# A routed MLP's tile pipeline: rounding on POOL and PSUM copies on DVE in every second group of tiles

## The chip, the cores and the metric

The kernel runs on one core of one Trainium2 chip. The metric is device microseconds from launch to end, as a median of several runs. The profile is one further execution; its span runs from the first to the last instruction. Engines: PE (matmul), DVE (vector), ACT (scalar), POOL (GpSimd), SP (which issues most DMAs here).

## The reference

```python
x = x + moe(cond(x, ids))             # cond: FFN with low-rank expert corrections
x = x + fourier(mix(x, types))        # mix: two shared nets and one typed net

def activation_quant(x):
    scale = 127.0 / clip(max(abs(x), -1), 1e-5)
    return clip(round(x * scale), -128, 127) / scale
def bitlinear(x, w):                  # values: quantized rows times ternary weights
    return activation_quant(rmsnorm(x, 1e-8)) @ weight_quant(w).T
def bit_mlp(x, gate_w, down_w):
    gate, y = split(bitlinear(x, gate_w), 2)
    return bitlinear(silu(gate) * y, down_w)
moe = shared bit_mlp(x) + sum over top-2 of 8 experts (capacity 320) of weight * bit_mlp_e(x)
```

The shapes are 2048 tokens of 256 features; a bit_mlp has 512 hidden features. What is changed lies inside `bit_mlp`: between `silu(gate) * y` and the second `bitlinear`, and in the layout change ahead of the first.

## The kernel before

Three stages follow each other: the first FFN with its quantization and the router, then the tile pipeline that does all `bit_mlp`s, then the typed nets with the Fourier product.

The tile pipeline has MT = 36 tiles of 128 rows: 4 shared ones, 20 of experts (five tiles for each pair of experts, the middle one **mixed**, with 64 rows of either), and 12 shared ones. A tile g passes these steps, each on one engine:

- `q_turn` (PE): two transposes of the quantized rows into PSUM bank QT, the only one for this.
- `q_copy` (ACT, L1030): the turned rows from PSUM to `q_t`; for a mixed tile two half copies to `q_ta` and `q_tb`.
- `gate_up` (PE, L717): the gate and value products into two pairs of banks.
- `silu` (ACT, L1019): from PSUM to `g_sb`, a single buffer.
- `gate_times` (DVE): product into `hf` (L1394), then the row's maximum (L1396).
- `square` (ACT, L1046): the row's sum of squares.
- `chain` (POOL, L1712 to L1723): for a **group** of four tiles seven small operations that give the rounding factor (column 6 of `mst`) and the factor of the result.
- `rounded` (DVE, L1400): `hf * factor + 1.5 * 2^23`, in place.
- `h_turn` (PE, L727), `h_copy` (ACT, L1041): transposes of `hf`, and their copy to `h_t`.
- `down3` (PE, L736): the down product into the single bank DN.
- `result` (DVE, L1409 and L1412): the scaled product to `xs` or, for experts, to `ys`, which SP stores to `y_d`.

Each engine runs one written-out loop `for i in range(MT + OUT)`, and in iteration i does the step of tile i - lag: lags are 0 for `q_turn` and `q_copy`, FLIP = 2 for `gate_up`, `silu`, `gate_times` and `square`, CUT = 8 for `rounded`, TURN = 9 for `h_turn` and `h_copy`, DOWN = 10 for `down3`, OUT = 11 for `result`. Inside an iteration the order is: PE h_turn, gate_up, q_turn, down3; ACT silu, q_copy, h_copy, square; DVE result, rounded, gate_times. In iterations 1, 3, 5 and 7 ACT also casts stage-three weights (`s_high`, L1009) and DVE subtracts them (`s_low`, L1378); in 2, 4 and 6 DVE clips the last shared weights (`w_clip`, L1152 and L1154).

POOL's order in the pipeline is: 11 gathers of expert rows (L1688, indirect DMAs), then for each group k: `expert_scales(k)` (L1693, k < 4), `chain(k)`, and after chain(0) four and after chain(1) five more gathers. Ahead of chain(8), the last, it waits until all expert results are stored and issues the first four gathers of stage three (`gather_rows(0, 0)`, L1732); behind it come the other four. `combine` (DVE, iterations 39, 40, 43, 44) adds the gathered rows up for the first turn of stage three.

`hold` on POOL and `wait_ge` elsewhere are semaphore waits. `mch` counts chain operations, `hq1` rounded tiles, `q_tp` and `q_tc` turned and copied rows, `gu` gate products, `inv_ok` that the routing's row list `inv` is written.

Of the kernel before, what the change touches and what calls it, by code (L numbers as in the profile page):

```python
# [28 lines left out]
ALU = mybir.AluOpType  # L29
# [6 lines left out]
B, S, D = 8, 256, 256  # L36
N = B * S
F = 1024
KD, KF = D // P, F // P
# [15 lines left out]
HALF = CAP - MID * P  # L55
# [6 lines left out]
ROUND = 1.5 * 2.0 ** 23  # L62
# [4 lines left out]
HS = 8  # L67
GROUP = 4
QS = 3


def need(eng, sem, value):

    if not (isinstance(value, int) and value <= 0):
        eng.wait_ge(sem, value)


def build(nc, a):
    ctx = ExitStack()
    with ctx:  # L80
        _program(nc, a, ctx)


def _program(nc, a, ctx):
# [126 lines left out]
    q_t = r3.put("q_t", [P, QS, KD, P], BF16)  # L211
    q_ta = r3.put("q_ta", [P, KD, P], BF16)
    q_tb = r3.put("q_tb", [P, KD, P], BF16)
    g_sb = r3.put("g_sb", [P, I], F32)
    hf = r3.put("hf", [P, HS, I], F32)
# [5 lines left out]
    mst = r3.put("mst", [P, 9, MT], F32)  # L221
# [28 lines left out]
    bank_b = [b[:, :].bitcast(BF16) for b in bank]  # L250
# [7 lines left out]
    def sem(name):  # L258
        return ctx.enter_context(nc.semaphore(name))
# [2 lines left out]
        w1l w2h w2l m1 m1e m2 mh ml a_sp b0_sp b1_sp w2_sp b2_sp w_abs w_mm w_rd w_thr w_cmp w_out low_ps lowh lowl  # L262
        h_ps hh hl l2_ps low2s low2t_ps low2h low2l c_ps c_done csq camax cch cq1 cq2 ct_ps ct_sb lg_ps lg_sb
        route r_sub r_exp cnt_rd r_ps r_inv oh_ok oh_used built2 tsc rows_ok q_tp q_tc gu msg silu hmul hsq hmax
        mch hq1 h_tp h_tc dn y_ok s_hi s_lo gix comb xb rows_in xt_ps x4h x4l hp inv_ok h4h h4l l2d ne_a
        ne_d thi tsp g1_ps gh_ok gt_ok g2_ps gch gexp pool_held sync_held zh zl f_ps f_ok o_out g1_in bias_in""".split()
    q = namedtuple("Signals", names)(*[sem(n) for n in names])
    w_in = [[sem(f"w_in{k}{c}") for c in range(WC)] for k in range(2)]
# [14 lines left out]
    QT, GB, YB, HT, DN, RB = 7, (0, 2), (1, 3), (4, 6), 5, 6  # L283
# [18 lines left out]
    FLIP, CUT, TURN, DOWN, OUT = 2, 8, 9, 10, 11  # L302

    def tile_of(g):

        if g < NF:
            return "shared", 0, g
        if g < NE:
            return "expert", (g - NF) // TE, (g - NF) % TE
        return "shared", 0, g - ST  # L310

    def expert(g):
        return NF <= g < NE
# [4 lines left out]

    def mixed(g):
        return expert(g) and (g - NF) % TE == MID  # L320

    def late(i, lag):

        return i - lag if 0 <= i - lag < MT else None
# [176 lines left out]
    def _(pe):  # L501
# [217 lines left out]
            last.then_inc(q.gu, 1)  # L719

        def h_turn(g):
            pe.wait_ge(q.hq1, g + 1)
            need(pe, q.h_tc, g - 1)
            if g == 1:
                pe.wait_ge(q.inv_ok, 1)
            for k in range(KI):
                last = nc.tensor.transpose(bank[HT[g % 2]][:, k * P:(k + 1) * P], hf[:, g % HS, k * P:(k + 1) * P], id_f[:, :])  # L727
            last.then_inc(q.h_tp, 1)
# [128 lines left out]
    def _(act):  # L857
# [148 lines left out]
        def s_high(i, k):  # L1006

            act.wait_ge(s_in[k], 16 * i)
            cp(sw[:, ds(i - 1, 1), 0, k, :].rearrange("p a f -> p (a f)"), raw[k][:, :]).then_inc(q.s_hi, 1)  # L1009
# [37 lines left out]

        for i in range(MT + OUT):
            for lag, work in ((FLIP, silu), (0, q_copy), (TURN, h_copy), (FLIP, square)):
                if late(i, lag) is not None:  # L1050
                    work(late(i, lag))
            if i in SPLIT_AT:
                c = SPLIT_AT.index(i)
                s_high(c // 2 + 1, c % 2)


# [69 lines left out]
    def _(v):  # L1126
        ts, tt, stt, red = (nc.vector.tensor_scalar, nc.vector.tensor_tensor, nc.vector.scalar_tensor_tensor,
                            nc.vector.tensor_reduce)
# [17 lines left out]
        def w_clip(n, c, odd):  # L1146

            cs = slice(c * F, (c + 1) * F)
            k = c // KD
            if c == 0:  # L1150
                v.wait_ge(q.w_thr, 2 * (n + 1))
            ts(w_dst(n)[:, cs], w_raws[odd][:, cs], -2.0, wthr[:, k:k + 1], ALU.mult, ALU.is_lt).then_inc(q.w_cmp, 1)  # L1152
            v.wait_ge(q.w_cmp, WC * n + c + 1)
            stt(w_dst(n)[:, cs], w_raws[odd][:, cs], wthr[:, 2 + k:3 + k], w_dst(n)[:, cs], ALU.is_lt, ALU.subtract).then_inc(q.w_out, 1)  # L1154
# [167 lines left out]
        src, d = 0, 1  # L1322
        while d < NT:
# [3 lines left out]
            src, d = 1 - src, 2 * d  # L1327
# [47 lines left out]
        def s_low(i, k):  # L1375
            v.wait_ge(q.s_hi, 2 * (i - 1) + k + 1)
            hi, lo = (sw[:, ds(i - 1, 1), c, k, :].rearrange("p a f -> p (a f)") for c in range(2))
            tt(lo, raw[k][:, :], hi.bitcast(F32), ALU.subtract).then_inc(q.s_lo, 1)  # L1378


        def combine(p, j):

            t = TP * p + j
            v.wait_ge(gath[j], 32 * (p + 1))
            gat = gat_of(p)
            row = flat(xs[:, ds(t, 1), :])
            stt(row, gat[:, 2 * j, :], flat(wts[:, 0:1, ds(t, 1)]), row, ALU.mult, ALU.add).then_inc(q.comb, 1)
            v.wait_ge(q.comb, 2 * t + 1)
            stt(gat[:, 2 * j, :], gat[:, 2 * j + 1, :], flat(wts[:, 1:2, ds(t, 1)]), row, ALU.mult, ALU.add).then_inc(q.comb, 1)  # L1389
# [8 lines left out]
        def rounded(g):  # L1398
            v.wait_ge(q.mch, 7 * (g // GROUP) + 6)
            ts(hf[:, g % HS, :], hf[:, g % HS, :], mst[:, 6, g:g + 1], ROUND, ALU.mult, ALU.add).then_inc(q.hq1, 1)  # L1400

        def result(g):
            v.wait_ge(q.dn, g + 1)
            v.wait_ge(q.mch, 7 * (g // GROUP) + 7)
            kind, i, j = tile_of(g)
            if kind == "shared":
                if g == 0:
                    v.wait_ge(q.xs_in, 16)
                stt(xs[:, j, :], bank[DN][:, 0:D], mst[:, 8, g:g + 1], xs[:, j, :], ALU.mult, ALU.add).then_inc(q.y_ok, 1)  # L1409
            else:  # L1410
                need(v, y_out[j], 16 * i)
                ts(ys[:, j, :], bank[DN][:, 0:D], mst[:, 8, g:g + 1], None, ALU.mult).then_inc(q.y_ok, 1)  # L1412

        for i in range(MT + OUT):
            for lag, work in ((OUT, result), (CUT, rounded), (FLIP, gate_times)):
                if late(i, lag) is not None:
                    work(late(i, lag))
            if i in SPLIT_AT:
                c = SPLIT_AT.index(i)
                s_low(c // 2 + 1, c % 2)  # L1420
            if i in CLIP_AT:
                w_clip(E, CLIP_AT.index(i), 0)
            if i in COMBINE_AT:
                combine(0, COMBINE_AT.index(i))
# [119 lines left out]
    def _(g):  # L1544
        ts, tt, copy = nc.gpsimd.tensor_scalar, nc.gpsimd.tensor_tensor, nc.gpsimd.tensor_copy

        def hold(sem, value):


            need(g, sem, value)  # L1550
            if not isinstance(value, int):
                g.sem_inc(q.pool_held, 1)
# [123 lines left out]
        for rows, h, js in ((slice(0, P), 0, slice(0, MID)), (slice(0, P), 1, slice(MID + 1, TE)),  # L1676
                            (slice(0, HALF), 0, slice(MID, MID + 1)), (slice(HALF, P), 1, slice(MID, MID + 1))):
            n = js.stop - js.start
# [20 lines left out]
        def chain(k):  # L1699

            n = 7 * k
            first = GROUP * k
            t = slice(first, first + GROUP)
            ssq, amax, var, r, m, rm, a_, am, od = (mst[:, c, t] for c in (0, 1, 3, 4, 5, 7, 6, 3, 8))

            def four(c):
                return c.broadcast_to([P, GROUP])

            down_scale = tscale[:, first - NF:first - NF + GROUP, 1] if expert(first) else four(wscale[:, 0, 1:2])
            hold(q.hsq, first + GROUP)  # L1710
            hold(q.hmax, first + GROUP)
            ts(var, ssq, 1.0 / I, 1e-8, ALU.mult, ALU.add).then_inc(q.mch, 1)  # L1712
            hold(q.mch, n + 1)
            tt(r, var, four(MHALF), ALU.pow).then_inc(q.mch, 1)
            hold(q.mch, n + 2)
            tt(am, amax, r, ALU.mult).then_inc(q.mch, 1)
            hold(q.mch, n + 3)
            ts(m, am, 1e-5, 1.0 / 127.0, ALU.max, ALU.mult).then_inc(q.mch, 1)
            hold(q.mch, n + 4)
            tt(rm, m, four(MONE), ALU.pow).then_inc(q.mch, 1)  # L1720
            hold(q.mch, n + 5)
            tt(a_, r, rm, ALU.mult).then_inc(q.mch, 1)
            tt(od, m, down_scale, ALU.mult).then_inc(q.mch, 1)  # L1723

        def gather_rows(p, part=None):

            if part != 1:
                hold(q.xt_ps, KD * p)
                copy(gidx[:, :].rearrange("p (j k) -> p k j", k=2), slots[:, :, ds(TP * p, TP)]).then_inc(q.gix, 1)
                hold(q.gix, p + 1)  # L1730
            for n in range(2 * TP) if part is None else range(part * TP, part * TP + TP):
                g.indirect_dma_start(gat_of(p)[:, n, :], None, y_d, bass.IndirectOffsetOnAxis(ap=gidx[:, n:n + 1], axis=0)).then_inc(gath[n // 2], 16)  # L1732
# [88 lines left out]
```

## Time and profile before

| what | value |
|---|---|
| median of 3 runs | 626.42 us (625.12 to 629.93) |
| profiled execution | 627.31 us |
| its span | 625.6 us, 9833 instructions |
| PE busy | 549.1 us (88%) |
| DVE busy | 386.4 us (62%) |
| ACT busy | 286.2 us (46%) |
| POOL busy | 174.5 us (28%) |
| mean granted TensorE clock | 0.934 |

Busy time is that of executing instructions; waits on semaphores are not in it. The profiled execution has 1.7 us outside its span. In the rows below a line number is that of the code above. In a timeline, the bracket behind an instruction is the time that its engine stood idle before it and what ended that; PE's durations are modelled.

### The profile page before, as it was taken

Reading aid. Unit: us, or ns where it says so; the run is one execution under the profiler, and the core shown is the slowest. Engines: PE = TensorE matmul, PEld = TensorE weight load, DVE = VectorE, ACT = ScalarE, POOL = GpSimd, SP = SyncE. Lnnn points to the kernel's source line nnn. Section 1 sums busy time; section 2 is a strip of 40 time slices with the busy share of each in tenths; the row PEclk is TensorE's granted clock in tenths of the full one; section 3 lists DMA queues with packets and bytes.
Section 4 is the critical chain, followed back from the end, with each engine's and each line's share of the span. In section 5 each row is a group of like instructions: output and inputs, shape, how many; then the busy total and the mean of one; then the engine's idle time right before and its main releaser. Section 6 shows DMA issues by size and latency. Waiting matters only on the chain.

```text
span 625.6 us, 9833 instructions
## 1 busy us (share of the span) xinstructions
PE 549.1 (88%) x3262; PEld 461.2 (74%) x3262; DVE 386.4 (62%) x655; ACT 286.2 (46%) x591; POOL 174.5 (28%) x247
## 2 busy tenths in 40 slices
PE   2799999998746688886798999999999999999983
PEld 2588898987632255564586898889987899878982
DVE  2357978885787788898654723745258453583314
ACT  2446656555415598896443423532245222451210
POOL 4373728140606772438600050001400010000000
PEclk9789999999586599999998998999999999999986
DMA  7833454435152311111362312312224020330001
GB/s 168 299 101 103 144 152 143 117 102 154 66 202 81 117 32 52 51 59 52 95 213 97 134 46 90 102 34 102 55 80 134 0 101 0 102 102 17 18 1 34
DMA packets 31756, 58.67 MB, mean 94 GB/s; under 512 B 7907, under 2 KB 19269, under 8 KB 31717
## 3 DMA queue, kind: packets, MB, share of 16 engines
q1 hardware_dynamic: 27988, 50.66, 25.4%
q0 software_dynamic: 2368, 5.91, 3.8%
q10 hardware_dynamic: 1360, 1.61, 0.9%
q8 instruction: 21, 0.34, 0.2%
q14 instruction: 19, 0.15, 0.1%
HBM read 52.39 MB, written 5.78 MB: 93 GB/s over the span
## 4 chain that ended last, share of the span: by engine, by line
PE 68%; DVE 15%; issue 6%; ACT 4%; POOL 3%; DMA 1%; SPq 1%; DVEq 0%; ACTq 0%; POOLq 0%
PE bank L796 22%; PE bank L768 15%; PE bank L775 7%; PE bank L613 6%; PE bank L563 3%; PE bank L717 3%; DVE hf L1394 2%; PE bank L823 2%; PE bank L806 2%; PE bank L736 2%; ACT g_sb L1019 1%; DVE wq L1152 1%; PE bank L727 1%; DVE wq L1154 1%; SPq L358 1%
## 5 line engine op out<-in xcount | busy, mean ns | idle before, releaser
L1500 DVE SCALAR_TENSOR_TENSOR ring_lo<-bank,ring_hi 128x512 fp32r<-128x512 f32 x96 | 66.1, 690 | 121.9 <-ACT ring_hi L1095 121.7
L1095 ACT ACTIVATE ring_hi<-bank 128x512 fp32r<-128x512 f32 x96 | 57.2, 598 | 160.6 <-PE bank L768 95.0
L796 PE MATMUL bank<-ring_hi,sw 128*128 128x512 f32 x256 | 91.2, 397 | 2.7 <-DVE nets L1439 2.3
L768 PE MATMUL bank<-x_hi,sw 128*128 128x512 f32 x256 | 91.4, 403 | 1.6 <-DVE x_lo L1430 1.6
L796 PEld LDWEIGHTS bank<-ring_hi,sw 128*128 128x128 f32 x256 | 48.6, 190 | 15.9 <-issue 5.1
L768 PEld LDWEIGHTS bank<-x_hi,sw 128*128 128x128 f32 x256 | 49.0, 192 | 13.0 <-DVE x_lo L1430 1.8
L1757 POOL TENSOR_TENSOR xs<-gat,bias_b 128x1024 f32 (+1 forms) x3 | 7.3, 2428 | 158.9 <-DVE gat L1389 158.9
L768 PE MATMUL bank<-x_lo,sw 128*128 128x512 f32 x128 | 51.4, 401 | 0.0
L796 PE MATMUL bank<-ring_lo,sw 128*128 128x512 f32 x128 | 50.8, 397 | 0.0
L1494 DVE TENSOR_TENSOR tw_lo<-raw,tw_hi 128x1024 fp32r<-128x1024 f32 x32 | 39.1, 1223 | 8.8 <-ACT tw_hi L1089 8.4
L613 PE MATMUL bank<-w_hi,h_hi 128*128 128x288 f32 x128 | 39.3, 307 | 1.3 <-issue 1.3
L563 PE MATMUL bank<-x_hi,w_hi 128*128 128x512 f32 x64 | 28.8, 450 | 11.4 <-DVE w_lo L1170 10.4
L613 PE MATMUL bank<-w_hi,h_lo 128*128 128x288 f32 x128 | 38.5, 300 | 0.0
L613 PE MATMUL bank<-w_lo,h_hi 128*128 128x288 f32 x128 | 38.4, 300 | 0.0
L796 PE MATMUL bank<-ring_hi,tw_lo 128*128 128x256 f32 x128 | 36.2, 283 | 0.0
L796 PE MATMUL bank<-ring_hi,tw_hi 128*128 128x256 f32 x128 | 36.1, 282 | 0.0
L775 PE MATMUL bank<-x_hi,tw_hi 128*128 128x256 f32 x128 | 36.1, 282 | 0.0
L796 PE MATMUL bank<-ring_lo,tw_hi 128*128 128x256 f32 x128 | 36.0, 281 | 0.0
L775 PE MATMUL bank<-x_lo,tw_hi 128*128 128x256 f32 x128 | 35.7, 279 | 0.0
L775 PE MATMUL bank<-x_hi,tw_lo 128*128 128x256 f32 x128 | 35.7, 279 | 0.0
L1089 ACT CAST tw_hi<-raw 128x1024 fp32r<-128x1024 f32 x32 | 33.4, 1045 | 1.8 <-DMA raw<-in_wi 1.8
L1204 DVE SCALAR_TENSOR_TENSOR h_lo<-bank,h_hi 128x512 fp32r<-128x512 f32 x32 | 21.9, 688 | 19.8 <-ACT h_hi L902 19.8
(266 smaller groups left out, 1429.4 us busy)
## 6 DMA issues: line engine op xcount, KB each, us to landing
raw<-in_wi SPq DMA_DIRECT2D x16, 512.0 KB, 3.3
raw<-in_wo SPq DMA_DIRECT2D x16, 512.0 KB, 3.5
w_raw<-in_gT SPq DMA_DIRECT2D x10, 512.0 KB, 4.1
w_odd<-in_gT SPq DMA_DIRECT2D x8, 512.0 KB, 3.7
raw<-in_sw SPq DMA_DIRECT2D x8, 512.0 KB, 4.0
w_raw<-in_dT SPq DMA_DIRECT2D x5, 512.0 KB, 3.3
y_d<-ys SPq DMA_DIRECT2D x20, 128.0 KB, 1.7
w_odd<-in_dT SPq DMA_DIRECT2D x4, 512.0 KB, 4.0
```

The costliest lines, as they stand in the source:

```text
L563: mm(bank[UB[f]][:, :], w[:, k, fs], x[:, k, :], start=n == 0, stop=False, skip_group_check=True)
L613: last = mm(bank[OB[j]][:, 0:UP], h[:, f, j * P:(j + 1) * P], w[:, f, c0:c0 + UP], start=f == 0 and n == 0, stop=False, skip_group_check=True)
L717: last = mm(bank[out_bank][:, :], lhs, w[:, k * 2 * I + c0:k * 2 * I + c0 + I], start=n == 0, stop=n == len(seq) - 1)
L736: last = mm(bank[DN][:, 0:D], lhs, w[:, GW + k * D:GW + (k + 1) * D], start=n == 0, stop=n == len(seq) - 1)
L768: last = mm(out[:, :], w[:, k, fs], x[:, k, :], start=m == 0, stop=m == len(seq) - 1)
L775: last = mm(out[:, b * S:(b + 1) * S], w[:, k, fs], x[:, k, b * S:(b + 1) * S], start=b == 0 and m == 0, stop=m == len(seq) - 1, skip_grou ...
L796: last = mm(bank[AC[m]][:, cs], w[:, f, ms], x[:, cs], start=f == 0 and t == 0 and b != 1, stop=f == KF - 1 and t == 2, skip_group_check=True)
L1089: cp(split_dst(tw1, tw2, *CHUNKS[c], 0), raw[c % 2][:, :]).then_inc(q.thi, 1)
L1095: fn(ring[st % 3][0][:, :], bank[HB[st % 3]][:, :], ACT.Relu).then_inc(q.h4h, 1)
L1204: stt(h_lo[:, f, :], bank[UB[f]][:, :], 0.0, h_hi[:, f, :].bitcast(F32), ALU.max, ALU.subtract).then_inc(q.hl, 1)
L1494: tt(lo, raw[c % 2][:, :], hi.bitcast(F32), ALU.subtract).then_inc(q.tsp, 1)
L1500: stt(lo[:, :], bank[HB[st % 3]][:, :], 0.0, hi[:, :].bitcast(F32), ALU.max, ALU.subtract).then_inc(q.h4l, 1)
```

## The change

POOL takes over `rounded` in odd groups (tiles 4 to 7, 12 to 15, 20 to 23, 28 to 31), directly behind the chain of the group and counted on a new semaphore `hq2`. In the same groups DVE takes over `q_copy` from ACT; it stands in DVE's iteration where `rounded` of the other groups stands. `h_turn` waits for the counter that belongs to the tile. ACT gets one more wait, on `inv_ok`, ahead of its weight casts.

```diff
+    def by_pool(g):
+        return g // GROUP % 2 == 1
+    def rounded_by(g, pool):
+        return sum(1 for n in range(g + 1) if by_pool(n) == pool)
...
         def h_turn(g):
-            pe.wait_ge(q.hq1, g + 1)
+            if by_pool(g):
+                pe.wait_ge(q.hq2, rounded_by(g, True))
+            else:
+                pe.wait_ge(q.hq1, rounded_by(g, False))
...
 # ACT
             for lag, work in ((FLIP, silu), (0, q_copy), (TURN, h_copy), (FLIP, square)):
-                if late(i, lag) is not None:
-                    work(late(i, lag))
+                g = late(i, lag)
+                if g is not None and not (work == q_copy and by_pool(g)):
+                    work(g)
             if i in SPLIT_AT:
                 c = SPLIT_AT.index(i)
+                act.wait_ge(q.inv_ok, 1)
                 s_high(c // 2 + 1, c % 2)
...
 # DVE
+        def q_copy(g):
+            v.wait_ge(q.q_tp, g + 1)
+            need(v, q.gu, g - QS + 1)
+            src = bank_b[QT][:, 0:D]
+            if mixed(g):
+                src = src.rearrange("p (k c) -> p k c", k=KD)
+                nc.vector.tensor_copy(q_ta[:, :, 0:HALF], src[:, :, 0:HALF])
+                nc.vector.tensor_copy(q_tb[:, :, HALF:], src[:, :, HALF:]).then_inc(q.q_tc, 1)
+            else:
+                nc.vector.tensor_copy(q_t[:, g % QS, :, :].rearrange("p k c -> p (k c)"), src).then_inc(q.q_tc, 1)
...
-            for lag, work in ((OUT, result), (CUT, rounded), (FLIP, gate_times)):
-                if late(i, lag) is not None:
-                    work(late(i, lag))
+            for lag, work in ((OUT, result), (CUT, rounded), (0, q_copy), (FLIP, gate_times)):
+                g = late(i, lag)
+                if g is not None and (work in (result, gate_times) or by_pool(g) == (work == q_copy)):
+                    work(g)
...
 # POOL, at the end of chain(k)
             tt(od, m, down_scale, ALU.mult).then_inc(q.mch, 1)
+            if by_pool(first):
+                hold(q.mch, n + 6)
+                for g_ in range(first, first + GROUP):
+                    ts(hf[:, g_ % HS, :], hf[:, g_ % HS, :], mst[:, 6, g_:g_ + 1], ROUND, ALU.mult, ALU.add).then_inc(q.hq2, 1)
```

## Rows read from the trace of the kernel before

**Rows 1.** The page, part 4: shares of the chain that ended last.

```profile
PE 68%; DVE 15%; issue 6%; ACT 4%; POOL 3%; DMA 1%; SPq 1%; DVEq 0%; ACTq 0%; POOLq 0%
```

**Rows 2.** Stretches: us, busy us (x) of PE, PEld, DVE, ACT, POOL; clock; DMA; GB/s.

```profile
190.00:220.00 30.00, 20.02 (x69) 7.94 (x68) 21.87 (x27) 18.27 (x39) 22.45 (x24) 0.58 0.34 103
220.00:281.00 61.00, 53.19 (x376) 35.73 (x374) 54.47 (x100) 54.83 (x133) 26.18 (x51) 1.00 0.15 49
```

**Rows 3.** Chain of work inside the pipeline: start us, us, what.

```profile
275.15 0.70 ACT g_sb L1019
275.88 0.76 DVE hf L1394
...
277.26 0.48 DVE ys L1412
...
277.88 0.60 PE bank L736 x4
278.48 0.44 PE bank L727 x4
278.92 0.88 PE bank L717 x4
279.82 0.70 ACT g_sb L1019
```

**Rows 4.** Groups by line: out<-in, shapes, count | busy us, mean ns | idle before.

```profile
L1439 DVE COPY nets<-bank 128x512 f32<-128x512 f32 x12 | 8.3, 688 | 8.6 <-PE bank L796 8.3
...
L1030 ACT COPY q_t<-bank 128x256 bf16<-128x256 bf16 x32 | 11.6, 364 | 9.7 <-PE bank L705 9.7
...
L1592 POOL TENSOR_TENSOR b_st<-b_raw,b_st 32x512 fp32r<-32x512 f32 x4 | 5.1, 1271 | 0.5 <-POOL b_st L1589 0.4
...
L1183 DVE COPY logits<-bank 128x8 f32 (+1 forms) x16 | 2.5, 156 | 1.4 <-PE bank L536 1.4
...
L1589 POOL CAST b_st<-b_raw 96x512 fp32r<-96x512 f32 x4 | 2.4, 608 | 5.5 <-PE bank L549 5.5
```

**Rows 5.** Timeline, ACT and DVE in iteration 5: start us, us, engine, line.

```profile
203.25 0.36 ACT L1030 COPY q_t<-bank 128x256 bf16<-128x256 bf16 x1
203.44 1.28 DVE L1154 SCALAR_TENSOR_TENSOR wq<-w_raw,wthr,wq 128x1024 bf16<-128x1024 f32 x1
...
204.64 0.74 DVE L1394 SCALAR_TENSOR_TENSOR hf<-bank,mst,g_sb 128x512 f32<-128x512 f32 x1
205.42 0.63 ACT L1046 ACTIVATE m_junk<-hf 128x512 bf16<-128x512 f32 x1 [1.80 <-DVE hf L1394]
...
207.11 1.23 DVE L1378 TENSOR_TENSOR sw<-raw,sw 128x1024 fp32r<-128x1024 f32 x1 [1.00 <-ACT sw L1009]
```

**Rows 6.** Timeline, POOL from chain(1) to chain(2), and DVE's round of tile 8.

```profile
224.70 1.09 POOL L1688 DMA_INDIRECT xg<-q_d,inv  x1 [0.15 <-issue]
...
231.13 0.40 POOL L1712 TENSOR_SCALAR mst<-mst 128x4 f32<-128x4 f32 x1
...
234.61 0.20 POOL L1722 TENSOR_TENSOR mst<-mst 128x4 f32<-128x4 f32 x1
...
235.66 0.48 DVE L1400 TENSOR_SCALAR hf<-hf,mst 128x512 f32<-128x512 f32 x1
```

**Rows 7.** Timeline, POOL from chain(7) to chain(8), ACT's last square, DVE's round.

```profile
283.10 0.20 POOL L1723 TENSOR_TENSOR mst<-mst,wscale 128x4 f32<-128x4 f32 x1
...
287.88 0.94 POOL L1732 DMA_INDIRECT gat_first<-y_d,gidx  x1 [0.30 <-issue]
...
288.84 0.19 ACT L1046 ACTIVATION_READ_ACCUMULATOR m_junk<-hf 128x1 f32 x1
...
289.16 0.19 POOL L1712 TENSOR_SCALAR mst<-mst 128x4 f32<-128x4 f32 x1 [0.33 <-ACT m_junk L1046]
...
293.16 0.49 DVE L1400 TENSOR_SCALAR hf<-hf,mst 128x512 f32<-128x512 f32 x1 [0.80 <-POOL mst L1722]
```

**Rows 8.** DVE's rounds by line: count, ns min/median/max, first and last start.

```profile
L1400 DVE TENSOR_SCALAR hf<-hf,mst x36: 475/478/706, 215.2 to 297.4; 128x512 f32<-128x512 f32 x36
```

More of the change, by code:

```diff
@@ L264, in _program @@
         route r_sub r_exp cnt_rd r_ps r_inv oh_ok oh_used built2 tsc rows_ok q_tp q_tc gu msg silu hmul hsq hmax
-        mch hq1 h_tp h_tc dn y_ok s_hi s_lo gix comb xb rows_in xt_ps x4h x4l hp inv_ok h4h h4l l2d ne_a
+        mch hq1 hq2 h_tp h_tc dn y_ok s_hi s_lo gix comb xb rows_in xt_ps x4h x4l hp inv_ok h4h h4l l2d ne_a
         ne_d thi tsp g1_ps gh_ok gt_ok g2_ps gch gexp pool_held sync_held zh zl f_ps f_ok o_out g1_in bias_in""".split()
```

## The prediction

> **What bounds the kernel now.** I read the page's chain of work first, then the stretches, then the chain inside the tile pipeline, then the rows of the two operations that move, and last POOL's own order. [rows 1] says that PE carries 68% of the chain that ends last; the change touches none of PE's work, so it can matter only in the tile pipeline, between about 190 and 300 us, and only through what PE waits for there. [rows 2] splits that pipeline: up to 220 us PE runs at a granted clock of 0.58 and DVE is the busiest of the three engines that carry the tiles (21.87 of 30 us, with weight clips and splits in between); from 220 to 281 us the clock is 1.00 and ACT (54.83 of 61 us), DVE (54.47) and PE (53.19) are nearly level, with POOL at 26.18. So it looks as if DVE and ACT were full and POOL had room. [rows 3] says something else: it is the chain through two tiles, and it closes on itself. From one silu at 275.15 to the one two tiles on at 279.82 are 4.67 us: silu 0.73 to the start of the gate product, gate product, maximum and result 1.38 to the result's start (277.26), then 0.62 to the down product, which may overwrite the only DN bank once the result has left it, 0.60, the turn 0.44, the gate matmuls 0.90, and silu again. Neither `q_copy` nor `rounded` is a link of it. Between two such silus there is another whose loop is as long, so a tile costs 2.33 us, and the engines are full only in the sense that each loop's links lie in the other loop's gaps.
>
> **The change part by part.** Sixteen of 36 tiles are in odd groups (1, 3, 5, 7).
>
> *Rounds leave DVE.* Sixteen tensor_scalars at a median of 478 ns [rows 8] go, 7.6 us of DVE. As rounded(g) is no link of [rows 3], I credit nothing; between zero and all of it, the row of the loop decides.
>
> *q_copy moves from ACT to DVE.* ACT gives up 14 plain copies at 364 ns [rows 4], 5.1 us, and two mixed pairs. On DVE the copy reads 256 bf16 columns of PSUM, which no row shows. Two DVE copies out of PSUM bound it: 8 columns took 156 ns and 512 took 688 (so 1.06 ns a column), which makes 256 columns 0.42 us at one column a step, and 0.29 if 16-bit columns go at two. In the queue the next instruction starts some 0.08 us before the end of the one in front (in [rows 5] the clip of 203.44 ends at 204.72 and the gate product starts at 204.64), so I count 0.21 to 0.34 a plain copy and 0.3 to 0.4 a mixed pair. In steady state it stands where the round stood, after the result and before the gate product, and is shorter than the round's 0.48. What it newly waits for is q_turn(g), which PE does right behind the gate matmuls that also release silu; behind it in DVE's queue stands the gate product, which waits 0.73 us for silu anyway. 0.1 for the wake and 0.34 fit in that, so 0. Were that cover gone, each of 12 steady copies would cost its 0.21 to 0.34.
>
> In the first iterations that cover is gone. [rows 5] shows iteration 5: DVE goes from one instruction to the next, ACT does q_copy at 203.25 and then idles 1.80 us until DVE's gate product of 204.64 is done, then squares and casts weights, and DVE waits 1.00 us for that cast. So ACT's q_copy was free and every DVE instruction is on the path. q_copy(4) to q_copy(7) come in exactly here: three plain and the mixed tile 6, 0.95 to 1.4 us. I take **E = 1.1**. The rounds that would pay for it are not there yet.
>
> *POOL rounds behind its chain.* POOL has no 128x512 tensor_scalar in this trace. Nearest rows [rows 4]: a cast of 512 columns with one input took 608 ns, a tensor_tensor of 512 columns with two inputs 1271. A tensor_scalar reads one tensor, so it stands with the cast, with two ALU steps more; I take 0.65 each in the queue, **R = 2.6** for four, and keep 2.2 (the cast, less the queue's overlap) and 5.1. The rounds themselves come in time: the chain of a group ends before DVE's first round of it (234.81 against 235.66 in [rows 6]), and PE takes one turn every 2.33 us while POOL makes one in 0.65. What counts is what stands behind them on POOL. In groups 3 and 5 that is only the next chain, and POOL has 35 of 61 us free there [rows 2]: 0.
>
> In group 1 it is five gathers, expert_scales(2) and chain(2). [rows 6]: the gathers begin at 224.70, right after chain(1), whose place the rounds now take; chain(2) starts at 231.13, and its factor is ready at 234.61 + 0.20 = 234.81. DVE rounds tile 8 at 235.66. The slack is 0.85 and POOL had no idle time in between, so chain(2) comes R late and DVE's round of tile 8, in order ahead of the gate product of tile 14, stalls for **A** = 2.6 - 0.85 = **1.75**. The silu of tile 14 needs expert_scales(2), which POOL does ahead of chain(2), 3.7 us before that factor, and is in time. The five gathers' rows are read by expert_scales(3), a group later. The late gate product delays its silu's successor by the loop of [rows 3], which has no slack to give it back.
>
> In group 7 it is gather_rows(0, 0), four gathers, and then chain(8), the last. [rows 7]: chain(7) ends at 283.30, the gathers follow, and chain(8) starts at 289.16, 0.13 after the square it needs (288.84 + 0.19 = 289.03); the gathers ended at 288.82. So only 0.34 of the delay is covered by the wait for the square, less the 0.1 of waking: **B** = 2.6 - 0.25 = **2.35**. Next late is DVE's round of tile 32, which waited for this chain already (0.80 us idle at 293.16), POOL's last four gathers, and the combine that needs them: all of it the path to the second half of the kernel.
>
> *The new wait of ACT on inv_ok* stands before the first weight cast. DVE raises it by one copy of 20 columns before its first tile work, and ACT has two q_copies to do first. If that cover were gone it would cost that copy, near the 156 ns of the 8 columns in [rows 4]. I take 0.
>
> **The sum.** E 1.1 + A 1.75 + B 2.35 = 5.2 us. The profiled execution took 627.31 us (span 625.6 and 1.7 around it), so it would become 632.5; it lies 0.9 above the median of 626.42, and against that the forecast is **631.6 us**, 0.8% slower.
>
> *One rule beside it.* The Trainium skill, GPSIMD Engine Reference, section 3.1, gives a best case of 1.8 cycles an element for a tight loop on this engine and 769 ns for 512 elements; as an estimate by that page R would be 3.1 and the sum 6.1. The cast's 608 ns in [rows 4] is quicker than that, and no row shows a tensor_scalar of this size.
>
> **Rivals.**
>
> *Two-input speed on POOL (0.22).* If a tensor_scalar with two steps and a column of factors goes as slowly as the tensor_tensor of [rows 4], R = 5.1 and the sum is E 1.1 + A 4.25 + B 4.85 = 10.2: **636.6**. For it: POOL's rates in this trace depend on what it reads. Against: the factor is one value a row. Slower by over 1% (6.3 us) begins at R = 3.15, or 0.79 us a round.
>
> *ACT sets the pace, and the kernel is not slower (0.08).* If the 90% that ACT is busy in [rows 2] were the bound, each of the 16 copies taken off ACT would give back its 0.364: 5.8 gained against 5.2 paid, **625.8**. For it: 54.83 of 61 us. Against: the loop of [rows 3] adds up to the measured 4.67 without any copy, and in [rows 5] the ACT copy is followed by 1.80 us of waiting. It decides when a copy is worth over 0.33 us.
>
> *The delay on POOL is hidden (0.07).* If the chains came early enough, or DVE found other work, only E would be left: **627.5**. Against it: 0.85 us of slack in [rows 6] and 0.25 in [rows 7] are all there is.
>
> *DVE and POOL block each other (0.08).* In [rows 8] the same round on DVE took 475 to 706 ns, so something holds it at times, and the long ones lie beside POOL's gathers. A round of DVE at the end of an even group may fall on POOL's first round of the odd group behind it; four times at most, each at most one POOL round of 0.65: 2.6 more, **634.2**. Against: POOL's rounds come where DVE's next rounds have been taken out, so that mostly nothing is left to collide. The Trainium skill, SBUF — State Buffer, section "Who interferes with whom", says that a VectorE instruction in a 2-port mode, tensor_scalar among them, and a GpSimd instruction hold one port pair in turn, each for a whole instruction. By that rule the spread of [rows 8] is such blocking.
>
> **How the numbers follow.** The forecast itself has 0.55: with the bounds E 0.95 to 1.4 and R 2.2 to 3.6 its own range is 0.95 + 1.35 + 1.95 = 4.25 to 1.4 + 2.75 + 3.35 = 7.5, so 630.7 to 633.9. The range to hold 8 in 10 reaches down to the case of the hidden delay, 627.5, and up to the case of two-input speed, 637.0; what lies outside is the pace case and the upper end of a slow POOL. A measurement of this kernel can tell about 1% from no change. Slower by over 1% means over 632.7: the two-input case (0.22), the collisions (0.08) and the upper fifth of the forecast (0.10), together 0.40. Faster by over 1% (under 620.2) would need far more than the pace case gives: 0.03, out of its share. Within 1%: 0.57.
>
> **What would show it.** In the profile after: POOL's 16 tensor_scalars at 0.6 to 0.8 us each; silus still two to 4.66 us between 245 and 280 us in odd and even groups alike (if odd groups run shorter, the loop was not the bound); DVE's copy at 0.29 to 0.42, with no wait for q_turn longer than silu's; the gate products of tiles 2 to 5 late by 0.2 more at each copy; DVE's round of tile 8 waiting nearly 2 us for POOL's factor; chain(8) starting behind POOL's gathers and not behind the square. I am wrong if chain(2) is ready before DVE gets to tile 8, if the round of tile 32 does not wait longer than 0.80, or if the steady pace moves.

## The result, and the profile after

The changed kernel takes 631.83 us as a median (628.78 to 634.40), the kernel before 626.33 in the same comparison: a ratio of 1.0072 (95% interval 1.0054 to 1.0091), 5.5 us more. 631.6 was forecast. The profiled execution took 632.64 us (span 630.9) where that of before took 627.31 (span 625.6). So the total came out as predicted, but, as the stages below show, not from the predicted parts alone.

The chain that ended last, page part 4 after (before: [rows 1]), first line by engine:

```profile
PE 65%; DVE 13%; POOL 9%; issue 7%; ACT 3%; DMA 1%; SPq 1%; DVEq 0%; POOLq 0%; ACTq 0%
```

POOL's share has grown from 3% to 9%, that of PE has fallen from 68% to 65%: POOL now stands in PE's way at a few places. They are found in the groups by line inside the pipeline, after (190 to 310 us; count | busy us, mean ns | idle before and what ended it; before: [rows 4, 8]):

```profile
L1752 POOL TENSOR_SCALAR hf<-hf,mst 128x512 f32<-128x512 f32 x16 | 10.8, 697 | 0.4
L1413 DVE TENSOR_SCALAR hf<-hf,mst 128x512 f32<-128x512 f32 x20 | 9.6, 482 | 4.1 <-POOL mst L1747 4.1
L1424 DVE COPY q_t<-bank 128x256 bf16<-128x256 bf16 x14 | 4.0, 287 | 1.5 <-PE bank L713 1.3
```

POOL's round takes 697 ns (0.65 was assumed), DVE's copy 287 (0.29 to 0.42 was the bound), and DVE's 20 remaining rounds wait 4.1 us for POOL's factors, where the 36 of before waited 0.80 in all. The 4.1 us are two waits, one behind group 1 and one behind group 7. The first, in POOL's timeline after and then DVE's (start us, us; before: [rows 6]):

```profile
221.08 0.28 POOL L1737 TENSOR_SCALAR mst<-mst 128x4 f32<-128x4 f32 x1 [4.54 <-ACT m_junk L1057]
...
224.90 2.71 POOL L1752 TENSOR_SCALAR hf<-hf,mst 128x512 f32<-128x512 f32 x4
227.76 1.09 POOL L1713 DMA_INDIRECT xg<-q_d,inv  x1 [0.16 <-issue]
...
234.19 0.20 POOL L1737 TENSOR_SCALAR mst<-mst 128x4 f32<-128x4 f32 x1
...
237.32 0.20 POOL L1747 TENSOR_TENSOR mst<-mst 128x4 f32<-128x4 f32 x1
```

```profile
234.44 0.75 DVE L1407 SCALAR_TENSOR_TENSOR hf<-bank,mst,g_sb 128x512 f32<-128x512 f32 x1 [0.32 <-ACT g_sb L1030]
...
237.56 0.49 DVE L1413 TENSOR_SCALAR hf<-hf,mst 128x512 f32<-128x512 f32 x1 [1.26 <-POOL mst L1747]
```

From 224.90 to 227.76 the four rounds stand where the gathers stood; chain(2) starts at 234.19 instead of 231.13, its factor is ready at 237.52, and DVE, which did not wait before, stands idle for 1.26 us at the round of tile 8. The second wait, in the timelines after of POOL, DVE, ACT (the last square) and PE (before: [rows 7]):

```profile
285.14 2.71 POOL L1752 TENSOR_SCALAR hf<-hf,mst 128x512 f32<-128x512 f32 x4
...
292.18 0.95 POOL L1761 DMA_INDIRECT gat_first<-y_d,gidx  x1 [0.30 <-issue]
293.20 0.29 POOL L1737 TENSOR_SCALAR mst<-mst 128x4 f32<-128x4 f32 x1
...
296.44 0.20 POOL L1747 TENSOR_TENSOR mst<-mst 128x4 f32<-128x4 f32 x1
...
304.84 2.40 POOL L1786 TENSOR_TENSOR xs<-gat_first,bias_b 128x1024 f32<-128x1024 f32 x1 [2.93 <-DVE gat_first L1402]
```

```profile
296.67 0.49 DVE L1413 TENSOR_SCALAR hf<-hf,mst 128x512 f32<-128x512 f32 x1 [2.83 <-POOL mst L1747]
```

```profile
290.43 0.19 ACT L1057 ACTIVATION_READ_ACCUMULATOR m_junk<-hf 128x1 f32 x1
```

```profile
297.21 1.11 PE L738 MATMUL bank<-id_f,hf 128*128 128x128 f32 x4 [2.63 <-DVE hf L1413]
```

chain(8) now follows the last gather without a gap (293.13 to 293.20), while the square that it needs was done at 290.62, so the gathers release it and not the square; DVE's round of tile 32 waits 2.83 us (0.80 before), and PE behind it 2.63.

All profiles are compared below by the same stages, counted from the first silu so that what comes before cancels: from silu of tile 0 to that of tile 6, then 6 to 8, 8 to 14, 14 to 16, 16 to 31, 31 to 35, then to POOL's first addition of the bias (L1786 after; before it is at 301.41). "Pipeline" is their sum, "rest" the time from there to the end of the span. All in us.

| kernel | 0-6 | 6-8 | 8-14 | 14-16 | 16-31 | 31-35 | 35-bias | pipeline | rest | ratio (95%) |
|---|---|---|---|---|---|---|---|---|---|---|
| before | 20.40 | 6.80 | 14.58 | 5.64 | 36.31 | 9.52 | 14.60 | 107.85 | 324.19 | 1 |
| after | 21.27 | 7.33 | 14.50 | 6.91 | 36.26 | 9.37 | 16.45 | 112.09 | 326.06 | 1.0072 (1.0054 to 1.0091) |
| e1_groups35 | 20.40 | 6.81 | 14.75 | 5.53 | 36.27 | 9.52 | 14.53 | 107.81 | 324.43 | 0.9990 (0.9968 to 1.0013) |
| e2_group1 | 21.27 | 7.50 | 14.54 | 6.61 | 36.33 | 9.52 | 14.50 | 110.27 | 321.43 | 1.0015 (0.9999 to 1.0032) |
| e3_group7 | 20.41 | 6.80 | 14.57 | 5.64 | 36.57 | 9.37 | 16.50 | 109.86 | 321.36 | 0.9972 (0.9953 to 0.9990) |
| e4_rounds_only | 20.41 | 6.80 | 14.51 | 7.26 | 36.27 | 9.37 | 16.62 | 111.24 | 324.50 | 1.0039 (1.0016 to 1.0063) |
| e5_before_again | 20.40 | 6.80 | 14.56 | 5.63 | 36.32 | 9.52 | 14.55 | 107.79 | 324.54 | 1.0002 (0.9974 to 1.0030) |
| e6_group7_again | 20.41 | 7.43 | 14.54 | 5.65 | 36.57 | 9.36 | 16.46 | 110.42 | 324.74 | 0.9996 (0.9969 to 1.0023) |
| e7_max_late_before | 21.18 | 7.85 | 14.08 | 5.34 | 34.29 | 8.93 | 14.85 | 106.52 | 321.29 | 0.9944 (0.9921 to 0.9967) |
| e8_max_late_after | 22.03 | 7.47 | 13.53 | 8.02 | 33.48 | 8.86 | 17.36 | 110.75 | 327.61 | 1.0056 (1.0030 to 1.0082) |
| e9_copies_only | 21.28 | 7.49 | 14.73 | 5.53 | 36.72 | 9.52 | 14.56 | 109.83 | 321.27 | 0.9966 (0.9946 to 0.9986) |
| e10_after_again | 21.27 | 7.49 | 14.49 | 6.94 | 36.28 | 9.36 | 16.54 | 112.37 | 326.12 | 1.0053 (1.0020 to 1.0085) |
| e11_best | 20.39 | 6.79 | 14.20 | 5.39 | 33.03 | 8.68 | 14.47 | 102.95 | 321.49 | 0.9865 (0.9833 to 0.9898) |
| e12_late_max_only | 20.42 | 6.79 | 14.15 | 5.35 | 34.29 | 8.93 | 14.48 | 104.41 | 324.48 | 0.9922 (0.9899 to 0.9946) |

The pipeline of after is 4.24 us longer: 0.87 up to tile 6, 0.53 more up to tile 8, 1.27 from tile 14 to 16, 1.85 at the end, less 0.28 in small pieces. From tile 16 to 31, groups 4 to 7 and so two of either kind, nothing changes (36.31 and 36.26). Outside the pipeline the first stage ended 0.81 earlier in this profile and the rest took 1.87 longer.

### The profile page after: what moved, and what is told of

Its sections match the earlier page's. It is cut to its first block, busy times and chain, and to the rows that moved or that the text cites. A ratio compares the mean times of both kernels' runs of the same rounds, so it can differ in the third digit from the quotient of the medians.

```text
span 630.9 us, 9837 instructions
## 1 busy us (share of the span) xinstructions
PE 553.1 (88%) x3262; PEld 463.1 (73%) x3262; DVE 385.3 (61%) x657; ACT 282.6 (45%) x573; POOL 184.2 (29%) x263
## 4 chain that ended last, share of the span: by engine, by line
PE 65%; DVE 13%; POOL 9%; issue 7%; ACT 3%; DMA 1%; SPq 1%; DVEq 0%; POOLq 0%; ACTq 0%
PE bank L807 22%; PE bank L779 15%; PE bank L786 7%; PE bank L621 6%; PE bank L571 3%; POOL xg L1713 3%; PE bank L834 2%; PE bank L725 2%; PE bank L817 2%; DVE wq L1165 1%; DVE hf L1407 1%; PE bank L747 1%; POOL gat_first L1761 1%; SPq L366 1%; DVE h_lo L1217 1%
## 5 line engine op out<-in xcount | busy, mean ns | idle before, releaser
L807 PE MATMUL bank<-ring_hi,sw 128*128 128x512 f32 x256 | 92.6, 402 | 2.7 <-DVE nets L1464 2.3
L1786 POOL TENSOR_TENSOR xs<-gat,bias_b 128x1024 f32 (+1 forms) x3 | 7.3, 2426 | 160.5 <-DVE gat L1402 160.5
L571 PE MATMUL bank<-x_hi,w_hi 128*128 128x512 f32 x64 | 28.8, 450 | 11.6 <-DVE w_lo L1183 10.5
```

The lines of the kernel that those rows point to most:

```text
L571: mm(bank[UB[f]][:, :], w[:, k, fs], x[:, k, :], start=n == 0, stop=False, skip_group_check=True)
L807: last = mm(bank[AC[m]][:, cs], w[:, f, ms], x[:, cs], start=f == 0 and t == 0 and b != 1, stop=f == KF - 1 and t == 2, skip_group_check=True)
```

## The experiments

**One place at a time.** Theory: the cost sits at three places (E: DVE's copies of tiles 4 to 7; A: chain(2) late; B: chain(8) late) and the steady pace is the loop of [rows 3], which the change doesn't touch. Rival: odd groups run at another pace everywhere.

```diff
-        return g // GROUP % 2 == 1
+        return g // GROUP in (3, 5)       # e1_groups35
+        return g // GROUP == 1            # e2_group1
+        return g // GROUP == 7            # e3_group7, e6_group7_again
```

> The change in groups 3 and 5 alone (8 of the 16 tiles); groups 1 and 7 as before. Theory (the loop through two tiles sets the pace, and rounds and copies are no link of it): no difference, within 0.5 us of before; silu of tile 12 to silu of tile 31 takes 46.66 us as before (230.63 to 277.29), although ACT and DVE have less to do. Rival (ACT sets the pace): 8 copies of 0.36 us given back, 2.9 us faster. Rival (POOL's rounds hold DVE up): up to 0.65 us slower a group, 1.3 us.

> The change in group 1 alone. Theory: the copies on DVE in iterations 4 to 7 (0.9 us) and the late chain(2) (1.3 to 1.75 us) are all there, the last group is not: 2.2 to 2.7 us slower than before; silu of tile 0 to silu of tile 30 grows from 81.59 us by 2.5; chain(8) starts 0.13 us behind the last square, as before. Rival (the time is lost in the last group): no difference.

> The change in group 7 alone. Theory: only POOL's four rounds ahead of the first gathers of stage three cost, 1.8 to 2.4 us slower; chain(8) starts behind the fourth gather, over 2 us later than the last square allows; silu of tile 0 to tile 31 as before (83.73 us). Rival (DVE's later rounds and combines have room for it): no difference.

Groups 3 and 5 alone cost and gain nothing, in the total and from tile 16 to 31 (36.27). Group 1 alone has E (21.27) and A (6.61), group 7 alone has B (16.50 against 14.60); neither has the other's. So the three places stand: with the 0.70 that group 1 alone loses from tile 6 to 8, the two pipelines are 2.42 and 2.01 us longer, and that of after 4.24. But the totals don't follow, and there both expectations failed: group 1 alone was 0.15% slower (0.9 us, where 2.2 to 2.7 were forecast), and the kernel with group 7 alone has a pipeline 2.0 us longer and was 0.28% faster than before. So it was measured once more, and the kernel before against itself:

> The kernel before once more, timed against itself, for a second profile and for what the comparison itself moves. No difference is due: ratio 1.000 with its interval; first silu to the first bias sum of stage three 107.85 us again within 0.2, while the first silu itself (193.56) and the time from the bias sum to the end (324.19) move by 1 to 3 us with the granted clock.

> The change in group 7 alone, a second time, as its tile pipeline was 2.0 us longer than before in the profile and its median 1.9 us shorter. If what made up for it was chance (granted clock in the stages around the pipeline), it is now 1 to 3 us slower than before. If a later start of stage three really meets better clock there, it is again 1 us or more faster, and the profile has again no low clock between 310 and 380 us.

Before against itself gives 1.0002. Group 7 gives 0.9996 this time: the gain was not seen again, nor was a loss of 2 us. B is as before (16.46); what differs is the rest, 324.74 where it was 321.36, with the same program. The totals of single parts are thus no measure of them; the stages are.

**The two halves of the change.** All 16 copies back on ACT, and all 16 rounds back on DVE:

```diff
 # e4_rounds_only: ACT's copies unconditional, none on DVE
-                if g is not None and not (work == q_copy and by_pool(g)):
+                if g is not None:
 # e9_copies_only: no rounds on POOL, all on DVE
-            if by_pool(first):
+            if False:
...
-                if g is not None and (work in (result, gate_times) or by_pool(g) == (work == q_copy)):
+                if g is not None and (work != q_copy or by_pool(g)):
```

> POOL rounds in all odd groups, but every q_copy stays on ACT (DVE does neither in odd groups). Theory: the time of the copies on DVE in iterations 4 to 7 (0.9 us) is not there, the two late chains are: 3.1 to 3.6 us slower than before; silu of tile 0 to tile 6 takes 20.40 us as before, not 21.27. Rival (the copies on DVE carry most of the cost): 1 us or less. Rival (a loss in stage three that comes with the late chains): 5 us.

> The kernel after with all 36 rounds back on DVE: only the q_copy of the odd groups is on DVE, and POOL has nothing new. Theory (the three terms add up): only E is left. From the first silu to that of tile 6 21.3 us as in the changed kernel (20.4 before); tiles 6 to 8, 12 to 14 and 14 to 16 as before (6.8, 4.7, 5.6); from tile 16 to 31 36.3 even though DVE now does copy and round in odd iterations; pipeline from the first silu to the bias's sum about 108.8 (107.85 before, 112.09 after). Rival (the gate clock, or something other than POOL's rounds, makes the late chains): tiles 14 to 16 take 6.6 or more, or the end of the pipeline 16.4, and the pipeline 110 to 112. Rival (DVE's time counts in steady state): tiles 16 to 31 take 37.5 or more, as two copies of 0.29 a tile pair no longer find room.

With the rounds alone E is gone (20.41) and A and B stay; with the copies alone E stays (21.28) and A and B are gone (5.53, 14.56). E belongs to the copies, A and B to POOL's rounds. The rounds alone make the pipeline 3.39 longer, as forecast (the total 0.39%, or 2.4 us). The copies alone were forecast at 108.8 for the pipeline and have 109.83: tiles 6 to 8 take 7.49 and not 6.8, and 16 to 31 take 0.41 more. Their total is 0.34% below before all the same, with a rest of 321.27. With the rounds alone DVE waits longer at tile 8 than in the full change, in DVE's timeline of that kernel:

```profile
234.62 0.47 DVE L1436 TENSOR_SCALAR ys<-bank,mst 128x256 f32<-128x256 f32 x1
236.74 0.48 DVE L1413 TENSOR_SCALAR hf<-hf,mst 128x512 f32<-128x512 f32 x1 [1.64 <-POOL mst L1747]
```

1.64 against 1.26: A is smaller where DVE comes late itself. The copies alone also show 0.41 more from tile 16 to 31 (group 7 alone, with 0.26, is the only other one that lost more than 0.02 there): in both, DVE does a copy and a round in the same iterations (with group 7 alone the copies of tiles 28 to 31 and the rounds of 20 to 23), and a little of it shows, not the 1.2 us and more of the rival.

**Is it really the loop?** [rows 3] has DVE's row maximum between the gate product and the result, in DVE's timeline of before:

```profile
276.66 0.69 DVE L1396 TENSOR_REDUCE mst<-hf 128x1 f32<-128x512 f32 x1
```

If the loop sets the pace, taking that one link out must shorten the tiles; DVE's busy time is the same either way. The maximum goes one iteration later, behind the result:

```diff
+        def row_max(g):                   # the maximum, taken out of gate_times
...
-            for lag, work in ((OUT, result), (CUT, rounded), (FLIP, gate_times)):
+            for lag, work in ((OUT, result), (FLIP + 1, row_max), (CUT, rounded), (FLIP, gate_times)):
```

> The kernel before, with DVE's row maximum moved behind the next result (lag 3 instead of directly behind the gate product), nothing of the change. Theory: the maximum (0.61) is a link of the loop through two tiles only because it stands ahead of result, so the loop falls from 4.67 to 4.06 us and the pace becomes that of DVE and ACT, 2.17 us a tile: silu of tile 16 to tile 31 takes 33.5 to 34.7 us instead of 36.31, the kernel is 2.5 to 4 us faster. Rival (ACT or DVE already set the pace): 36.3 again, no difference.

> The changed kernel with the same move. Theory: with the loop shortened, ACT's saved copy and DVE's saved round now count: odd groups run at 2.0 to 2.1 us a tile, even ones at 2.17; silu of tile 16 to tile 31 takes 32 to 34 us, and the kernel is 3 to 5 us faster than the changed one, that is from 1 us slower to 2 us slower than before. Rival: the copies and rounds that were moved are worth nothing in any case: the same gain as without the change, 2.5 us or less.

In before 16 to 31 falls from 36.31 to 34.29, inside what was forecast: the maximum is a link of the loop, and the loop sets the pace. What sets the pace that is left was not taken apart. The total is 0.56% lower, as forecast too, but that is partly luck: the pipeline is only 1.33 us shorter, as the first tiles got slower by the move (21.18 where it was 20.40, and 7.85 from 6 to 8), and the rest is 2.9 shorter. In the changed kernel 16 to 31 falls to 33.48, also as forecast, but the total is hardly better than after, and that expectation failed. DVE waits longer for chain(2), in the timelines of POOL and DVE in this kernel:

```profile
235.12 0.20 POOL L1739 TENSOR_SCALAR mst<-mst 128x4 f32<-128x4 f32 x1
...
238.25 0.20 POOL L1749 TENSOR_TENSOR mst<-mst 128x4 f32<-128x4 f32 x1
...
238.49 0.48 DVE L1415 TENSOR_SCALAR hf<-hf,mst 128x512 f32<-128x512 f32 x1 [2.70 <-POOL mst L1749]
```

2.70 us of waiting where after had 1.26. Most of it is a later chain: the first tiles are slower (22.03 where after has 21.27), chain(1) starts 1.38 later, and the factor of chain(2) is ready 46.01 us after the first silu and not 44.77; DVE itself comes only 0.20 sooner. At chain(8) the quicker loop does show: from the start of chain(7) to that of chain(8) POOL needs 11.98 us (11.79 in after), but the tiles pass quicker, and chain(8) starts 3.30 us behind the last square and maximum (2.59 in after). From tile 35 to the bias that makes 17.36, 2.51 over the 14.85 without POOL's rounds, where after was 1.85 over before.

**Putting it together.** The late maximum only from tile 8 on, and POOL's rounds with DVE's copies only in groups 3 to 6, where nothing but the next chain stands behind the rounds; and the same with no part of the change:

```diff
-        return g // GROUP % 2 == 1
+        return g // GROUP in (3, 4, 5, 6)     # e11_best; e12_late_max_only: return False
...
+            if g < 8:
+                row_max(g)                    # at the end of gate_times
...
-            for lag, work in ((OUT, result), (CUT, rounded), (0, q_copy), (FLIP, gate_times)):
+            for lag, work in ((OUT, result), (FLIP + 1, row_max), (CUT, rounded), (0, q_copy), (FLIP, gate_times)):
```

> The changed kernel once more. If the differences read from its first profile belong to the kernel: 21.27 us from the first silu to tile 6, about 6.9 from tile 14 to 16, 16.4 from tile 35 to the bias's sum, and a pipeline of 111.5 to 112.1 us. If the half microsecond between tiles 7 and 8 (7.33 for tiles 6 to 8 where 6.8 was forecast) is chance: 6.8 to 7.5 there. For the stage behind the pipeline (326.06 in the first profile, 324.2 to 324.5 before): if the change itself slows it, 325.5 or more again; if it is the clock's chance, anything between 321 and 327. Ratio 1.004 to 1.010.

> A version meant to keep what each part is good for: from tile 8 on, DVE's row maximum stands one iteration later, behind the result (the loop's link taken out); before tile 8 it stays where it was; POOL rounds and DVE copies in groups 3, 4, 5 and 6 alone, where nothing but the next chain stands behind POOL's rounds. Theory: from the first silu to tile 8 27.2 us as before; tiles 16 to 31 33.2 to 33.8 (36.3 before, 34.3 with the late maximum alone); no late chain at tile 16 nor at the end, 14.5 to 14.9 there; pipeline 103.5 to 105, total 622.5 to 624, ratio 0.990 to 0.995. Rival (the odd groups' help counts for nothing even in the shorter loop): tiles 16 to 31 at 34.3, as in the kernel below without it.

> The same without any of the change: the late maximum from tile 8 on, all rounds on DVE and all copies on ACT. Theory: first silu to tile 8 27.2, tiles 16 to 31 34.3, end 14.6 to 14.9, pipeline 105 to 105.8; total 623.5 to 625. What it and the kernel above differ by in tiles 16 to 31 is what POOL's rounds and DVE's copies are worth once the loop is shorter: 0.5 to 1 us if DVE's 1.2 us a tile pair then counts, 0 if not.

e11_best takes 619.13 us, 0.9865 of before (0.9833 to 0.9898), and beats both kernels, by more than its forecast of 622.5 to 624 (its pipeline, 102.95, was forecast at 103.5 to 105); e12_late_max_only takes 623.52, as forecast (its pipeline, 104.41, at 105 to 105.8). They differ by 1.26 us from tile 16 to 31 (33.03 and 34.29), a little more than forecast: once the maximum is out of the loop, time taken off DVE and ACT counts. Whether the rounds or the copies bring it was not taken apart. In DVE's timeline of e11_best only 0.18 is left here between the copy and the gate product (none to 0.46 in the tiles around):

```profile
252.47 0.67 DVE L1413 TENSOR_REDUCE mst<-hf 128x1 f32<-128x512 f32 x1
253.06 0.28 DVE L1428 COPY q_t<-bank 128x256 bf16<-128x256 bf16 x1
253.52 0.75 DVE L1407 SCALAR_TENSOR_TENSOR hf<-bank,mst,g_sb 128x512 f32<-128x512 f32 x1 [0.18 <-ACT g_sb L1030]
```

Its pipeline is 4.9 us shorter than before, its total 8.5; 2.7 of the difference is the rest (321.49 against 324.19 in the profiles), as in other kernels below, and is not shown to be a merit of the version. So it is beside e12_late_max_only: of 4.4 us in the total, the pipeline is 1.46. The changed kernel run again gives 1.0053, every stage within 0.2 us of its first profile.

## Why the prediction was right, and where it was not

The total was met within 0.3 us, and that was partly luck: the predicted parts add up to 5.2, and in the profile they are 0.87 + 1.27 + 1.85 = 3.99; two terms that were not predicted add 0.53 and 1.87, and small pieces (0.28) and an earlier start of the pipeline (0.81) take 1.09 off again.

- **Steady pace, 0**: right. 36.31 and 36.26, in odd and even groups alike, though DVE and ACT have 2.8 and 3.9 us less to do in the stretch from 220 to 281 us of after (us, busy us (x) of PE, PEld, DVE, ACT, POOL; clock; DMA; GB/s; before: [rows 2]):

```profile
220.00:281.00 61.00, 52.70 (x367) 35.16 (x366) 51.63 (x98) 50.95 (x116) 32.77 (x61) 0.99 0.14 48
```

  The pace rival is out by e1_groups35, and e7_max_late_before shows the loop. One promised sign failed in the letter: the copies do wait for q_turn, 1.3 us over three of them, but the gate product behind them still waited for silu, so the cover held. It was smaller than the 0.73 of the prediction, which runs from the start of silu: in before, from 240 to 262 us, DVE stood idle for 0.24 to 0.65 us ahead of some gate products and not at all ahead of others. And from tile 16 on, silus two tiles apart come every 4.66 to 5.10 us in either kernel; the 4.67 of [rows 3] is the shortest kind.
- **E = 1.1**: the mechanism right, the size 0.87. A plain copy moved the gate product by 0.20 (200.47 to 200.67 in the timeline below), the lower bound, and the mixed pair by 0.26. The copy's 287 ns are the lower of the two bounds as well, that of two 16-bit columns at a time.

```profile
200.47 0.28 DVE L1424 COPY q_t<-bank 128x256 bf16<-128x256 bf16 x1
200.67 0.73 DVE L1407 SCALAR_TENSOR_TENSOR hf<-bank,mst,g_sb 128x512 f32<-128x512 f32 x1
...
207.83 0.22 DVE L1421 COPY q_ta<-bank 128x128 bf16<-128x128 bf16 x1
207.96 0.21 DVE L1422 COPY q_tb<-bank 128x128 bf16<-128x128 bf16 x1
208.09 0.74 DVE L1407 SCALAR_TENSOR_TENSOR hf<-bank,mst,g_sb 128x512 f32<-128x512 f32 x1
```

- **R = 2.6**: 2.71 for four, 2.86 to the first gather behind them. The nearest row, the cast, was the right one; the two-input rival (5.1) is out. The Trainium skill, GPSIMD Engine Reference, section 3.1, has 769 ns as a best case for 512 elements; the trace has 697, and the measurement decides.
- **A = 1.75**: mechanism right, 1.27 in the full change. With the rounds alone it was 1.62 (7.26 less 5.64), near the forecast. The step that failed is the plain sum: A's slack of 0.85 was taken from before, but E and the clock step below make DVE itself late, by 1.32 at the silu of tile 14 (0.87 + 0.53 - 0.08 in the table), while chain(1) started only 0.90 late on POOL. And chain(2) was 0.35 quicker (3.33 us from its start to its factor, 3.68 before). The gathers begin 6.68 us behind the start of chain(1), 3.71 before; 2.86 of these 2.97 are the rounds, the other 0.11 a slower chain(1). So A comes to 2.97 + 0.90 - 0.35 - 0.85 - 1.32 = 1.35, near the measured 1.27.
- **B = 2.35**: chain(8) did come late by the forecast: its start moved from 289.16 to 293.20, 4.04, of which 1.58 is the tile's own shift (2.39 by the table, less the 0.81 by which the profile began earlier), so 2.46. But the chain itself took 3.44 us from its start to its factor where it had taken 3.97, which leaves 1.93, near the 1.85 of the stage. The step that failed is that the prediction took the chain's length as fixed.
- **inv_ok, 0**: no stage shows it; with ACT's new wait but without DVE's copies in group 1 the first six tiles take 20.4 as before (e1, e3, e4, e6).
- **Blocking of DVE and POOL**: no cost of it is seen, but it was hardly put to the test. None of DVE's 20 rounds falls on a round of POOL; the gate products and maxima that do take 750 and 686 ns, as elsewhere. The 20 rounds run at 476 to 527 ns, but the 706 of [rows 8] was tile 28, which POOL now rounds. Long rounds remain beside POOL's gathers: 607 and 625 in e4_rounds_only, 711 (tile 28 again) in e9_copies_only. The Trainium skill, SBUF — State Buffer, section "Who interferes with whom", has two such instructions take turns; no run here took the long rounds apart. Nor is it shown that chain(8) is quicker in after because DVE stands idle beside it: in e11_best it took 3.39 with DVE busy for two thirds of that time.

What the sum left out: **the clock step, 0.53 between tiles 6 and 8.** PE runs at the lower of its two levels (granted 0.50, 1.2 GHz) at the pipeline's start. The stretches of 2 us of before and then of after (us, busy us (x) of PE, PEld, DVE, ACT, POOL; clock; DMA; GB/s):

```profile
218.00:220.00 2.00, 2.00 (x14) 1.21 (x12) 0.65 (x1) 1.37 (x3) 0.00 (x0) 0.87 0.24 62
220.00:222.00 2.00, 1.49 (x13) 0.91 (x11) 1.72 (x4) 2.00 (x6) 0.93 (x2) 1.00 0.00 0
```

```profile
218.00:220.00 2.00, 2.00 (x10) 1.31 (x9) 0.55 (x1) 1.27 (x3) 0.00 (x0) 0.50 0.24 95
220.00:222.00 2.00, 2.00 (x13) 1.24 (x12) 1.28 (x3) 1.60 (x5) 0.83 (x2) 0.74 0.00 0
```

Read as one step from 0.50 to 1.00, the last rise comes at 218.5 and at 221.0, which is 25.0 and 28.3 us after the first silu. The 14 profiles fall into two sets: seven rise at 25.0 to 25.4 and take 6.79 to 6.81 from tile 6 to 8; seven at 28.3 to 28.8 and take 7.33 to 7.85. All six profiles in which the early stage is slower (21.18 or more from 0 to 6) are in the second, but so is e6_group7_again, whose early stage is as before. So the step came with every slower early stage, and it can come without one; what brings it was not taken apart.

**The rest, 1.9 us**, is the second term, and it stays open. Two stretches of stage three in before, in after and in e3_group7 (columns as above):

```profile
328.00:344.00 16.00, 13.72 (x53) 10.72 (x52) 6.84 (x8) 5.70 (x9) 0.00 (x0) 0.89 0.29 99
456.00:472.00 16.00, 15.85 (x86) 13.27 (x85) 8.73 (x14) 7.74 (x13) 0.00 (x0) 1.00 0.28 96
```

```profile
328.00:344.00 16.00, 13.71 (x54) 10.72 (x53) 7.71 (x10) 5.32 (x8) 0.00 (x0) 0.89 0.39 132
456.00:472.00 16.00, 15.81 (x68) 12.90 (x67) 5.43 (x8) 6.10 (x10) 0.00 (x0) 0.79 0.26 75
```

```profile
328.00:344.00 16.00, 13.71 (x60) 10.83 (x59) 7.80 (x10) 7.24 (x10) 0.00 (x0) 1.00 0.36 114
456.00:472.00 16.00, 15.91 (x85) 13.64 (x86) 9.55 (x17) 6.52 (x11) 0.00 (x0) 1.00 0.28 98
```

The clock falls at none, one or both of these places, and the rest goes with it: 321.3 to 321.5 in the five profiles without either (e2, e3, e7, e9, e11), 324.2 to 324.7 in the six with the first alone, 326.1 to 327.6 in the three with both, which are the three with the whole change. Both profiles of the changed kernel agree here to 0.06 us, and the mean granted clock of its executions points the same way: it is 0.922 to 0.930 in 14 of its 18 runs, and the four at 0.934 and 0.935 are its four quickest (628.78 to 629.94), while none of the 94 runs of before beside the experiments is below 0.932. So a lower clock comes with the changed kernel in most of its executions, and with it, it seems, a part of the 5.5 us. But a profile need not be typical: e3 and e6, one program, stand at 321.36 and 324.74, and that of e2_group1 (626.10) is the quickest of its 12 runs (median 629.13). What in the change brings the lower clock no run took apart, so the mechanism of these 1.9 us is not shown.

## What to carry to other kernels

An engine that is nearly full may set nothing: write out the loop through one or two tiles first, for here time saved beside that loop gained nothing, whatever the busy shares say, and counted only once the loop itself had been cut. When work goes to an idle engine, price it by what stands behind it in that engine's queue and by the slack of that, group by group; here only the groups with gathers behind them cost, and leaving those out while cutting the loop gave the fastest version. Don't add the delays as if they were independent: a lateness of one side eats into the wait on the other, and a quicker loop can make the same work on the other engine cost more, as at chain(8).

## What of the hardware was not expected

- The clock's rise in the pipeline comes 25.0 to 25.4 or 28.3 to 28.8 us after the first silu, with nothing between in 14 profiles, and the later rise goes with 0.5 to 0.7 us more from tile 6 to 8 (1.05 in e7_max_late_before, where the maximum was moved as well).
- Where the clock falls in stage three moves a total by 3 us or more, the same program included (321.36 and 324.74). This is more than A, B or E, so a part's price must be read from its stage.
- POOL's chain of seven small operations took 3.28 to 4.52 us from its start to its factor in the 14 profiles, and the share of that time in which DVE is busy does not settle it: 3.41 at 91% (chain(1) in before), 3.97 at 70% (chain(8) in before), 3.44 at 18% (chain(8) in after).
